# Wider stationary tiles for three small matmul groups of an attention loop

### What does this kernel compute?

```python
v = (x @ wqv_w.T + wqv_b).reshape(b, t, 3 * h, d)
q, vf, vb = (v[:, :, :h], v[:, :, h:2 * h], v[:, :, 2 * h:])
k = x[:, :, None, :] * wk[None, None]
a = _l1_scores(q, k)      # a[b,s,t,h] = -sum_w |q[b,s,h,w] - k[b,t,h,w]| / sqrt(w)
a = jnp.concatenate([a, jnp.zeros((b, 1, t, h), a.dtype)], axis=1)
a = jax.nn.softmax(a, axis=1)[:, :t]
bf = jnp.einsum('bsdh,bshw->bdhw', a, vf)
bb = jnp.einsum('bdsh,bshw->bdhw', a, vb)
o = (bf + bb).sum(axis=2).reshape(b, t, d)
y = o * jax.nn.sigmoid(1.702 * o)
return x + y @ fanin_w.T + fanin_b
```

### What does the change do?

The four bias matmuls of a half, 32 columns wide each, become one of 128 columns; `select` and `ksum` shrink from 128 partitions to the 12 that hold data, and the two memsets of `ksum` go. In `back` and `forward`, two matmuls of 32 columns for the two halves of the channels become one of 64 columns.

```diff
-        select = sbuf(whole, "select", [128, 128], BF16)
+        select = sbuf(whole, "select", [3 * HALF_NH, 128], BF16)
...
-        select32 = sbuf(ctx, "select32", [128, 128])
+        select32 = sbuf(ctx, "select32", [3 * HALF_NH, 128])
...
-        ksum = [sbuf(ctx, f"ksum{k}", [128, L], BF16) for k in range(2)]
+        ksum = [sbuf(ctx, f"ksum{k}", [3 * HALF_NH, L], BF16) for k in range(2)]
...
-                    for u in range(4):
-                        h, w0 = u // 2, 32 * (u % 2)
-                        pe.matmul(acc[g][32 * u:32 * u + 32, 0:HALF], vb[g][:, t, w0:w0 + 32],
+                    for h in range(2):
+                        pe.matmul(acc[g][64 * h:64 * h + 64, 0:HALF], vb[g][:, t, :],
                                   ex[t % 2][:, h * HALF:(h + 1) * HALF],
                                   start=(t == 0), stop=False, skip_group_check=True)
...
-                        for u in range(4):
-                            h, w0 = u // 2, 32 * (u % 2)
-                            mm = pe.matmul(acc[g][32 * u:32 * u + 32, GROUP * ROWS * q:GROUP * ROWS * q + cols],
-                                           vf[g][:, k, w0:w0 + 32],
+                        for h in range(2):
+                            mm = pe.matmul(acc[g][64 * h:64 * h + 64, GROUP * ROWS * q:GROUP * ROWS * q + cols],
+                                           vf[g][:, k, :],
                                            buf[:, k, h, :, :].rearrange("p t r -> p (t r)")[:, 0:cols],
                                            start=False, stop=(q == NG - 1 and k == NBLK - 1), skip_group_check=True)
...
                     for h in range(2):
-                        for j in range(HALF_NH):
-                            pe.matmul(bank[32 * j:32 * j + 32, h, 0:HALF], select[:, 32 * j:32 * j + 32],
-                                      ksum[g][:, h * HALF:(h + 1) * HALF], start=True, stop=False, skip_group_check=True)
+                        pe.matmul(bank[:, h, 0:HALF], select[:, :], ksum[g][:, h * HALF:(h + 1) * HALF],
+                                  start=True, stop=False, skip_group_check=True)
...
-                vec.memset(ksum[0][:, :], 0.0)
-                vec.memset(ksum[1][:, :], 0.0)
...
-    select = np.zeros((128, 128), f)
+    select = np.zeros((HALF_NH, 3, 128), f)
     for p in range(128):
         if not on_scalar(p % ROWS):
-            select[3 * (p // 32):3 * (p // 32) + 3, p] = -0.5
+            select[p // 32, :, p] = -0.5
```

More of the change, by code:

```diff
@@ L581, in _ @@
                         sp.sem_inc(turn_c, 1)
-                        sp.dma_start(ksum[g][0:3 * HALF_NH, :], scratch_ks[3 * HALF_NH * g:3 * HALF_NH * (g + 1),
+                        sp.dma_start(ksum[g][:, :], scratch_ks[3 * HALF_NH * g:3 * HALF_NH * (g + 1),
                                                                bass.ds(b * L, L)]).then_inc(pair_in[g], 16)
@@ L1167, in arrange @@
         "w4d": np.concatenate([w4, w4]), "w3b": np.concatenate([w3, b3, b4, b4]),
-        "ident": np.eye(128, dtype=f), "select": select,
+        "ident": np.eye(128, dtype=f), "select": select.reshape(3 * HALF_NH, 128),
         "wqr": w[0:NH * D].reshape(HP, 128, D).transpose(1, 0, 2).reshape(128, HP * D),
```

### Where does the old version spend its time?

One profiled execution on the slowest core, in us unless ns is written; L12 is line 12 of the kernel. 1 busy time (PEld: TensorE's weight loads), 2 busy tenths in 40 slices (PEclk: granted clock), 3 DMA queues, 4 the chain that ended last, 5 costly groups with the idle time before them and its releaser, 6 DMA issues. The chain is left out here.

```text
span 9244.7 us, 256257 instructions
## 1 busy us (share of the span) xinstructions
PE 9044.4 (98%) x115274; PEld 7335.2 (79%) x115274; DVE 7115.9 (77%) x5443; ACT 7702.4 (83%) x3699; POOL 97.0 (1%) x90
## 2 busy tenths in 40 slices
PE   9779999999999999999999999999999999999979
PEld 5338887799978998698857988888957987688867
DVE  1578888888888888888888888888888888888843
ACT  1149999999999999999999999999999999999933
POOL 0000000000000000000000000000000000000021
PEclk7789999999999999999999999999999999999988
DMA  0231010000001010101001010100010010100000
GB/s 3 87 102 16 2 16 2 16 2 16 2 2 16 2 16 2 16 2 16 2 2 16 2 16 2 16 2 16 2 16 2 2 16 2 16 2 2 2 12 4
DMA packets 135197, 113.27 MB, mean 12 GB/s; under 512 B 111238, under 2 KB 115152, under 8 KB 133949
## 3 DMA queue, kind: packets, MB, share of 16 engines
q1 hardware_dynamic: 134118, 96.87, 5.4%
HBM read 56.61 MB, written 40.22 MB: 10 GB/s over the span
## 5 line engine op out<-in xcount | busy, mean ns | idle before, releaser
L660 PE MATMUL sc<-ring,window 128*32 128x375 f32 x96000 | 7965.6, 478 | 1.7 <-DVE ring L781 1.7
L711 ACT ACTIVATE ring<-qx,xs 128x3000 f32<-128x3000 f32 x2624 | 7178.2, 2792 | 726.1 <-PE sc L660 725.2
L781 DVE TENSOR_SCALAR ring<-qx,xs 128x3000 f32<-128x3000 f32 x3376 | 6131.3, 1837 | 1480.2 <-PE sc L660 1404.0
L660 PEld LDWEIGHTS sc<-ring,window 128*32 128x32 f32 x96000 | 6156.1, 109 | 1275.7 <-issue 449.9
L633 PEld LDWEIGHTS acc<-ext,vf 128*32 128x32 f32 x9408 | 364.0, 109 | 37.5 <-issue 11.9
L620 PE MATMUL acc<-ex,vb 128*32 128x375 f32 x3088 | 383.4, 478 | 1.5 <-DVE ex L738 1.5
L633 PE MATMUL acc<-ext,vf 128*32 128x128 f32 (+1 forms) x9408 | 375.0, 270 | 0.2 <-DVE ext L746 0.2
L746 DVE STREAM_TRANSPOSE ext<-ex 128x768 f32<-128x768 f32 x385 | 374.1, 972 | 0.6
L696 ACT ACTIVATE ex<-sc 128x750 f32<-128x750 f32 x385 | 299.0, 777 | 5.6 <-PE sc L660 5.6
L1072 ACT ACTIVATE hid<-pu,b1c 128x500 f32<-128x500 f32 x192 | 122.5, 677 | 212.1 <-PE pu L1036 212.1
L649 PE MATMUL sc<-ksum,select 128*32 128x375 bf16 x3072 | 261.6, 324 | 35.7 <-DMA vf<-scratch_v 19.8
(11 more groups left out here) (169 smaller groups left out, 1421.0 us busy)
## 6 DMA issues: line engine op xcount, KB each, us to landing
qx<-scratch_qk SPq DMA_DIRECT2D x64, 375.0 KB
scratch_v<-vs SPq DMA_DIRECT2D x38, 480.0 KB, 4.2
scratch_qk<-qs SPq DMA_DIRECT2D x32, 375.0 KB, 2.7
vb<-scratch_v SPq DMA_DIRECT2D x128, 92.0 KB
vf<-scratch_v SPq DMA_DIRECT2D x64, 184.0 KB
scratch_v<-w SPq DMA_DIRECT2D x12, 480.0 KB, 4.2
xs<-scratch_x SPq DMA_DIRECT2D x16, 187.5 KB
vb<-scratch_v SPq DMA_DIRECT2D x128, 1.8 KB
```

What stands on the lines that cost most here:

```text
L660: mm = pe.matmul(bank[32 * j:32 * j + 32, h, 0:HALF], window[:, HALF_NH * g + j, ROWS - 1 - i:3 * ROWS - 1 - i], ring[:, slot, j, h * HALF ...
L711: act.activation(flat(ring[:, (HALF * g + k) % RING, :, :]), flat(qx[g][:, :, :]), ACT.Abs, bias=xs[g][:, 1, k:k + 1], scale=0.5).then_inc ...
L781: vec.tensor_scalar(flat(ring[:, (HALF * g + k) % RING, :, :]), flat(qx[g][:, :, :]), xs[g][:, 0, k:k + 1], xs[g][:, 1, k:k + 1], ALU.max, ...
```

### How long did it take before?

| What | Value |
|---|---|
| Time, median of 3 runs | 9250.21 us (9246.59 to 9261.07) |
| Profiled execution, time and span | 9246.59 us, 9244.7 us |
| TensorE matmul busy | 9044.4 us (98%), 115274 instructions |
| TensorE weight load busy | 7335.2 us (79%) |
| VectorE busy | 7115.9 us (77%) |
| ScalarE busy | 7702.4 us (83%) |
| Granted TensorE clock, 1000 to 8500 us | 1.00 |

### What happened to the run time?

The edit cost 3.4% of the run time.

| | Before | After |
|---|---|---|
| Time, median us | 9248.4 (9223.98 to 9261.07, 4 runs) | 9553.41 (9541.66 to 9571.28, 4 runs) |
| Ratio, 95% interval | | 1.0335 (1.0307 to 1.0363) |

A forecast was written before the change was run, and what follows sets the result against it. The prediction took TensorE to bound the attention phase. Waiting of 19 to 45 us for full-width matmuls and 15 to 30 us for pairs, less up to 20 us from issue, gave about +25 us: 9275 us, range 9205 to 9390.

The forecast's parts named there:

- TensorE sets the time: Attention phase: TensorE was taken to be the bound, as its main matmuls wait only 1.7 us in all.
- The four 32-column strips of the array stream as many columns as before, and 64-column pairs run side by side: Bias and back: if pairs run side by side, the groups keep their 0.33 us and 0.63 us.
- The far side: Back and forward: 64-column pairs run one after the other, the slow case; no chance of its own given.
- Forward gains nothing from half as many instructions: Forward: weight loads at about 1 ns a column may hold its 32 instructions, 30 ns apart; 64-column loads save nothing.
- What is added is waiting for the last of the staggered strips: Full-width matmuls wait for all four strips, 19 to 45 us; pairs at two places per tile, 15 to 30 us.
- shorter issue: Fewer, wider matmul instructions were to give back up to 20 us against the added waiting.
- The sum: Whole kernel: waiting less the gain from issue was put at about +25 us, forecasting 9275 us.
- The low end of 15 us for the pairs: Lower end of the 15 to 30 us for pairs losing about 40 ns at two places per tile.
- Slower: Whole kernel: the outcome of a longer time, chance 0.44, against faster 0.30 and within 0.2% 0.26.

### Why was the prediction wrong?

The main cause is the change of stationary width in the middle of a dense stream of matmuls. The kernel before has one width, 32 columns, all through its attention loop; the change puts six changes of width into 336 of the 384 tiles (32 to 128 and back, 32 to 64 and back, twice) and four into the others. Between matmuls of one width the next weight load starts 0.31 us ahead of its matmul, while the last matmuls still stream. At a change of width it starts together with its matmul, about 0.1 us after the last matmuls have streamed. One wide group between narrow ones cost 0.31 us on the timeline, and taking changes of width away gives time back: with the back and forward groups put side by side, so that 64 columns follow 64 and two of six changes go, the kernel took 9455 us instead of 9553, while the same move in the kernel with one width left the time as it was (ratio 1.0002).

Point by point:

- **TensorE sets the time.** Right. The main matmuls wait 1.7 us in 9.6 ms after the change too, and what TensorE lost came out as time in full.
- **The four 32-column strips of the array stream as many columns as before, and 64-column pairs run side by side.** Right. The two 64-column matmuls of back start together, their second records follow 0.36 us later, and the group takes 0.79 us; one after the other they would have needed twice the streaming time of 0.63 us. The far side that the prediction feared, pairs in sequence, did not happen. The Trainium skill's page "TensorEngine Tiling (Array Packing)", section "When to Use Tiling", has two-way column tiling for a stationary of 64 columns. The trace agrees (0.79 us for the group).
- **Forward gains nothing from half as many instructions, as weight loads hold it at 30 ns a record, about 1 ns a column.** It gained nothing, but the reason did not hold. The 30 ns was a misreading: in the kernel before, the first main matmul behind forward starts 0.88 us after forward's first record, not 0.95, which is 27 ns for each of 32. With only the bias widened, 24 narrow records of forward took 0.65 us, also 27 ns each, under the 32 ns that 1 ns a column gives for 32 columns. And forward made wide alone cost 92 us.
- **What is added is waiting for the last of the staggered strips, 34 to 75 us, less up to 20 us from shorter issue.** This step failed. It counted a wait for strips that end at different times, 50 to 118 ns at the bias and 40 ns at two more places of a tile, and left out that the next load no longer runs ahead. In the kernel before, back's first load starts 0.31 us ahead of its matmul. After the change it starts together with it, 0.43 us behind the start of the last narrow matmuls instead of 0.31; the matmul behind it is late by a further 0.05 us, and the way back to 32 columns costs 0.11 and 0.03 us. The measured size of the term was 305 us, made up of 102 us for the bias, 112 us for back and 92 us for forward when each was widened alone. The stagger itself goes: after the change the strips run in step, their four loads of 0.11 us each in bunches of 0.13 us, so the strips start within some 0.02 us of each other, and little is left of the wait that was counted. The 20 us from shorter issue showed in no run.
- **The sum.** About +25 us was forecast, and +305 us came. The low end of 15 us for the pairs has no source: 40 ns at the 722 places of back and forward is 29 us. There are 336 x 6 + 48 x 4 = 2208 changes of width; 9390 us as the top of the range left 0.06 us for each, and they cost 0.14. The trace before showed the first load of bias, back and forward 0.31 us ahead, while the previous group streamed; the question whether that survives a change of width was not asked. Slower had the largest chance (0.44), and slower came, but through a cost that the sum did not hold: the direction does not bear out the mechanism.

The Trainium skill, "TensorE: Matmul & The Clock Gate", section "Step-by-step: what each phase is for", says that TensorE pulls weight loads ahead of matmuls in flight when they go to the background weight buffer. The trace agrees as long as the width stays (0.31 us ahead for 32 after 32, 0.32 us for 64 after 64). At a change of width it shows a lead of 0.00 us: there the load is not pulled ahead, and the measurement decides.

That strips in step are slower is ruled out: with only the bias widened, 48 main matmuls took 3.79 us in step, as they do staggered in the kernel before. The three parts, each of which runs in step, also sum to the whole within 1 us, while each part is known to some 20 us.

Two things stay open. What the 0.1 us between the last stream and the first load behind a change consists of is not told apart by these runs. And the bias matmuls changed from 128 partitions to 12 together with their width, so their 102 us are not parted between the two; back and forward, with 128 partitions throughout, show the cost of width alone.

### What carries over to other kernels?

When the stationary tiles already fill the array side by side, as here, wider tiles stream no fewer columns, and every switch of width in between can cost a stop, here 0.14 us on average; fewer instructions were no gain here. Keep one width through a dense stream, or put the groups of another width next to each other: that alone took 98 us of 305 back here. Before such a change, look in the timeline at how far a group's first weight load runs ahead of its first matmul, since that lead is what can be lost.

### What did the runs show of the hardware?

- A weight load ran 0.31 us ahead of its matmul where 32 columns followed 32, and 0.32 us where 64 followed 64; where 32 followed 64, 64 followed 32, or 128 followed 32 or the reverse, it started with its matmul.
- One wide group between narrow ones cost 92 to 112 us in 336 to 386 places, about 0.27 to 0.29 us each, with 64 columns and 128 partitions as with 128 columns and 12 partitions.
- Two 64-column f32 matmuls shared the array: both started at 5024.62, and their second records at 5024.98, 0.36 us later, behind a change of width.
- Behind a wide group, the first load of another width came with 0.09 to 0.11 us added to the pace of the last matmuls, whether these took 0.31, 0.16 or 0.11 us.
- After a wide group, the four strips ran in step for the rest of the tile, and weight-load busy time fell from 7335.2 to 3919.5 us with 7% fewer loads. In step and staggered, 48 main matmuls took the same 3.79 us.
